# Two-layer graph network on one core: another semaphore gates each group's burst of gathers in the first layer

## The diff under test

The burst of gathers of group g waits until PE has finished the transposes of group g (`e_turned`), in place of the third unit of group g - 2 (`wmm`). For the first two groups there was no such wait before, and now there is one. `each_ring` gets a parameter `laps`, the number of rounds of the ring that are written out ahead of the loop; ACT's loop of the second layer now has two of them, and the others one as before.

```diff
-def each_ring(engine, count, body, ring=4):
-    for c in range(ring):
-        body(c, c, 0)
+def each_ring(engine, count, body, ring=4, laps=1):
+    for c in range(laps * ring):
+        body(c, c % ring, c // ring)
     assert count % ring == 0
-    with engine.Fori(0, (count - 2 * ring) // ring) as i:
+    with engine.Fori(0, count // ring - laps - 1) as i:
         for u in range(ring):
-            body(i * ring + (ring + u), u, i + 1)
+            body(i * ring + (laps * ring + u), u, i + laps)
     for u in range(ring):
         c = count - ring + u
         body(c, u, c // ring)
...
                 def gather(g, r, use):
                     pool.wait_ge(q["idx_ready"], g + 1)
                     need(pool, q["msg_ready"], g - RING + 1)
-                    need(pool, q["wmm"], 4 * (g - 2) + 3)
+                    pool.wait_ge(q["e_turned"], g + 1)
                     pool.sem_inc(q["gathers_begun"], 1)
                     for t in range(T):
                         pool.indirect_dma_start(
...
                     columns(g, s)
-                each_ring(a, G, body, RING)
+                each_ring(a, G, body, RING, 2)
                 total_out(G - 1, RING - 1)
                 rows_out(G - 1, RING - 1)
```

## The program it belongs to

```python
h = jnp.maximum(_layernorm(x), 0.0)
# first layer, edge_attr = edge_attr_16, HID = 256
hid = jax.nn.relu(edge_attr @ W1 + b1)                   # (E, 256)
w_edge = (hid @ W2 + b2).reshape(-1, 16, 16)
msgs = jnp.einsum('ei,eio->eo', h[src], w_edge)
aggr = jax.ops.segment_sum(msgs, dst, num_segments=12500)
out = aggr + h @ root + bias
x = x + relu(batchnorm(out) * gamma + beta)
h = jnp.maximum(_layernorm(x), 0.0)
# second layer, edge_attr = edge_attr_8
m = silu(jnp.einsum('ei,ej,ijh->eh', h[dst], edge_attr, W_msg_tp) * c1) @ W_msg_lin * c2
agg = jax.ops.segment_sum(m, src, num_segments=12500)
u = silu(jnp.einsum('ni,nh,ihk->nk', h, agg, W_upd_tp) * c3) @ W_upd_lin * c4
return x + h + u
```

## Where the time went without the edit

| | |
|---|---|
| time, median of 3 | 8827.98 us (8803.6 to 8840.02) |
| the profiled execution | 8860.82 us, span 8859.1 us |
| busy: PE, DVE, POOL, ACT | 83%, 73%, 64%, 50% |
| PE busy in tenths, 40 slices | 7 in nearly all of the first 28 (first layer), 9 in nearly all of the last 12 |
| granted PE clock | 0.8 in the first layer's slices, 0.9 or more behind it |
| POOL, gathers (line 703) | 3232 of 954 ns, 3082.3 us busy |
| PE, edge weights (line 813) | 12928 of 417 ns |
| DVE, product (line 877) and sum (line 884) | 1616 of 690 ns each, 1616 of 676 ns |

### One profiled run, no edit

How to read it: one execution, slowest core, us unless ns; L and a number is a source line. 1 busy time by engine, 2 the same in 40 slices (tenths; PEclk the granted TensorE clock), 3 DMA queues, 4 the chain that set the end, 5 groups by cost and what they waited for, 6 DMA issues and landing times. The chain is left out here.

```text
span 8859.1 us, 189093 instructions
## 1 busy us (share of the span) xinstructions
PE 7393.8 (83%) x52097; PEld 6326.6 (71%) x52097; DVE 6501.9 (73%) x16875; ACT 4441.1 (50%) x8258; POOL 5659.4 (64%) x4883
## 2 busy tenths in 40 slices
PE   5777777777777777777777778599999999999997
PEld 4555665656665566665555656499999999999996
DVE  5555665656665566665565656799999999999997
ACT  2333333333333333333333333478888877778874
POOL 4555555555555555555555556288888888878884
PEclk8888888888888888888888888799999999999999
DMA  2000000000000000000000001444444455554443
GB/s 45 14 14 14 15 15 15 15 14 15 15 15 14 14 15 15 15 15 14 14 14 14 15 14 29 94 73 75 74 74 75 73 73 73 73 72 73 75 73 55
DMA packets 702285, 335.45 MB, mean 38 GB/s; under 512 B 422862, under 2 KB 645928, under 8 KB 702256
## 3 DMA queue, kind: packets, MB, share of 16 engines
q0 software_dynamic: 336128, 66.50, 12.4%
q1 hardware_dynamic: 364946, 265.19, 11.9%
q10 hardware_dynamic: 1182, 3.44, 0.1%
HBM read 301.49 MB, written 33.15 MB: 38 GB/s over the span
## 5 line engine op out<-in xcount | busy, mean ns | idle before, releaser
L703 POOL DMA_INDIRECT xg<-gather_rows,idx x3232 | 3082.3, 954 | 2385.2 <-PE ps_w L813 1140.4
L813 PE MATMUL ps_w<-W2s,hT 128*128 128x256 f32 x12928 | 3432.4, 417 | 446.2 <-issue 418.2
L813 PEld LDWEIGHTS ps_w<-W2s,hT 128*128 128x128 f32 x12928 | 2707.9, 210 | 1131.7 <-issue 687.0
L1503 POOL DMA_INDIRECT sums<-total,row x1616 | 2545.4, 1575 | 564.9 <-issue 440.8
L1468 PE MATMUL ps_wide<-hot_col,placed 128*128 128x392 f32 x12928 | 2439.0, 346 | 15.8 <-issue 9.6
L742 ACT ACTIVATE hT<-ps_h,b1c 128x512 f32<-128x512 f32 x1616 | 1018.6, 681 | 2721.4 <-remote 2163.2
L1468 PEld LDWEIGHTS ps_wide<-hot_col,placed 128*128 128x128 f32 x12928 | 2317.7, 196 | 29.8 <-issue 22.9
L877 DVE TENSOR_TENSOR prod<-ps_w,xg 128x512 f32<-128x512 f32 x1616 | 1095.9, 690 | 1118.0 <-remote 560.8
L1401 ACT ACTIVATE square<-iota_col,minus_col 128x784 bf16<-128x784 int16 x1212 | 1060.5, 937 | 88.5 <-issue 66.1
L1306 DVE SCALAR_TENSOR_TENSOR placed<-ps_r,src_r,halves 128x512 fp32r<-128x512 f32 x1616 | 1096.9, 740 | 0.1
L884 DVE TENSOR_REDUCE msg<-prod 128x32 f32<-128x512 f32 x1616 | 1059.1, 676 | 0.0
(11 more groups left out here) (187 smaller groups left out, 4954.4 us busy)
## 6 DMA issues: line engine op xcount, KB each, us to landing
dst_row<-dst_rows SPq DMA_DIRECT2D x404, 256.0 KB
xg<-gather_rows,idx POOLq DMA_INDIRECT x3232
src_row<-src_rows SPq DMA_DIRECT2D x404, 128.0 KB
q_win<-q_rows SPq DMA_DIRECT2D x404, 96.0 KB
ea<-in_edge_attr SPq DMA_DIRECT2D x404, 64.0 KB
sums<-total,row POOLq DMA_INDIRECT x1616
e<-in_edge_attr SPq DMA_DIRECT2D x404, 32.0 KB
q_rows<-Q SPq DMA_DIRECT2D x13, 768.0 KB, 3.5
```

The source lines that it names most:

```text
L703: pool.indirect_dma_start(xg[r][:, t, :], None, k.rows, bass.IndirectOffsetOnAxis(ap=idx[r][:, t:t + 1], axis=0)).then_inc(xg_in[r][t], 16)
L813: last = pe.matmul(bank[:, w, :, :].rearrange("p i o -> p (i o)"), hT[half][:, j, col:col + P], k.W2[:, j, :], start=(j == 0), stop=(j == 1))
L1503: pool.indirect_dma_start(k.sums[t], bass.IndirectOffsetOnAxis(ap=row[r][:, t:t + 1], axis=0), total[r][:, t, :], None, compute_op=ALU.add ...
```

## Expected

It took the first layer to be bound by coupling between bursts and stalls without a visible releaser. A 250 us gain less a 140 us cost made 110 us less, 8720 us, 8 times in 10 between 8430 and 8980 us.

## Timing with the edit

New time over old: 0.9552, so faster.

The changed kernel takes 8452.47 us (median of 4, 8448.55 to 8466.78) against 8834.0 us of the kernel before in the same series. The medians are 382 us apart; the ratio is 0.9552, 95% interval 0.9505 to 0.9599, which is 4.5% less. The forecast was 110 us less.

A forecast was written before the change was run, and what follows sets the result against it.

The forecast's parts named there:

- quiet time: First layer: a later burst start leaves the other engines undisturbed just when PE and ACT start the next group.
- bursts that the forecast had set aside: First layer: groups where POOL comes late itself, not idle for PE; the forecast said nothing moves there.
- holds without a visible releaser: First layer: ACT's waits of 6.7 us, read as engines getting nothing to execute while a burst runs; an inference.
- the 109 of 223 bursts: First layer, 2000 to 5000 us: bursts where POOL was idle for PE, the only ones the change would move.
- A gain of a quarter: First layer: a quarter of ACT's 2.5 us surplus a group saved, 0.6 us x 404 = 250 us.
- A cost of 140 us: First layer: bursts end 1.4 us later in 109/223 of 404 groups, with half of that on the path.
- The other side: First layer: stalls last until a burst ends, so later starts cost 280 us, giving 9105 us; chance of slower 0.35.
- The second layer does not care: Second layer: PE is busy all the time, so ACT's extra written-out round should not matter; no size given.

## Review

### Why the forecast was right in its side and wrong in its size

The changed kernel takes 8452 us against 8834 us. **The main cause:** in the kernel before the third unit of edge weights, for which a burst of gathers waited, could be done 2.5 to 5.5 us before the burst ahead of it had ended, and then POOL often put the next burst right behind that one, after 0.3 to 2 us, where it otherwise pauses for about 2.6 us. That happened behind 98 of 401 bursts. During the second of two joined bursts PE, DVE and ACT came nearly to a stop: in one of 9.7 us PE was busy 2.6 us, DVE 2.5 us and ACT not at all. Of the 98 short pauses 84 were followed by a pause of POOL of 9.5 us on average, in which it waited for PE, which had fallen behind. The transposes end later in PE's order, so the new gate was never open 4 us ahead, in 400 groups, and every pause behind the first groups is 2.1 to 2.9 us. The pauses sum to 1041 us in place of 1496, the bursts to 43 us more, which makes 412 us; the spans differ by 408 us. Keeping the old semaphore and asking for its fourth unit, 1.8 us later, gave the same (8435 us, ratio 0.9501), and the new wait without the change to ACT's loop did too (8441 us), so it is the time at which the gate opens that counts. DVE's last part of the edge split as the gate, which let the bursts begin about 3 us ahead of the transposes' end with POOL's instructions as in the changed kernel, gave 10148 us.

That the side came out right was in part luck: later bursts did give the other engines quiet time, as forecast, but the gain came from bursts that the forecast had set aside.

Point by point, as the forecast put it:

- *No engine is near full in the first layer; what bounds it are holds without a visible releaser, tied to the bursts.* Right, and put down as an inference. With half of the gathers left out the holds were gone, PE was busy 98% of the time at its full clock and the kernel took 7155 us. The second half of each burst thus costs the changed kernel 8452 - 7155 = 1300 us, the lower clock that comes with it included.
- *The change moves only the 109 of 223 bursts for which POOL waited for PE; in the others POOL comes late itself and nothing moves.* This step failed. It took a wait that is over by the time POOL goes on for one without effect. The change acted just there: it took away the short pauses behind bursts during which the old gate had already opened. Most of the long pauses followed on them (84 of 95), and POOL's waits for PE went from 610.9 us in 3000 us to none. The list of waits shows the long pause and its releaser, but not the 0.3 us pause ahead of it that made it.
- *A gain of a quarter of what ACT waits more in a hold than it does for PE otherwise, 250 us.* Mis-sized. ACT's waits with no visible releaser fell from 1166.9 to 154.8 us in 3000 us. Not all of that is time won, since each group now has an ordinary wait for PE in its place (1263.9 us in place of 295.6); what was won is the 455 us in POOL's pauses.
- *A cost of 140 us, half of the bursts beginning 1.4 us later.* Did not come. It priced one burst, moved alone, and even that too low: POOL began 0.8 us behind its gate (3446.61 against 3445.82, the end of the third unit), so behind transposes that ended at 3448.00 this burst would have begun 2.2 us later, not 1.4. The whole ring of POOL, PE and ACT settled in another rhythm, in which no burst waits for PE and one begins every 12.5 us in place of 13.5 us on average. The cost that did come is the 43 us of slightly longer bursts.
- *The other side: every later start is paid in full, 9105 us.* Did not come, for the same reason. Slower kernels were found by opening the gate earlier (9389 us with no wait for PE, 10148 us with the wait for DVE's last part of the edge split), not later.
- *The second layer does not care for ACT's additional written-out round.* Right: 3302.5 us against 3306.9 us, and 3305.5 us without that round.

With the failed step mended, the sum can be read from the trace of the kernel before: take all pauses as 2.6 us, the mean of its 208 pauses between 2.05 and 4 us, and 403 x 2.6 = 1048 us stands against 1496 us, a gain of 450 us. That both short and long ones would become such pauses is known only from the runs.

### What to carry to other kernels

Where a burst of work of one engine slows all others, look at the pauses between bursts one by one, not only at the longest waits: a pause that is missing may be what makes the long one behind it. A gate that is open when its engine arrives can still matter by how early it opened, so look at the distribution of that lead before pricing a change of it. And before tuning the phase of such bursts, time them at half their length: here the choice between the transposes and DVE's last part of the edge split as the gate was worth 1700 us with eight gathers in a row and nothing with four, the other four left out.

### What the runs showed of the hardware

- A burst of 8 indirect gathers of 128 rows each (0.94 us each, 1.25 us apart, 9.8 to 9.9 us) lets PE, ACT and DVE run at first and then holds them. In the kernel before, in two bursts 0.3 us apart, PE's first gap of over 1 us with no visible releaser came 8.7 us behind the first one's start (3479.90 against 3471.22), and in the second burst its matmuls came singly, 1.4 to 2.8 us apart. Of the 89 times that ACT stood over 8 us ahead of a relu there, 84 ended in a pause between bursts. With bursts of 4 (4.7 us) no engine had such a hold. In the two bursts named the 16 DMA engines were busy 11% and 10% of the time, so it is not their bandwidth.
- What the held engines lack is not shown by any row. The Trainium skill, "Runtime: NRT & Kernel Launch", section "Instruction fetch mechanics", says that each sequencer fetches its instructions through a DMA queue of its own while it executes what it has. Engines that run on for some microseconds and then come drop by drop would fit a fetch that the gathers delay. The DMA record of the kernel before speaks against it: from 1000 to 5000 us, where there were holds all along, it has packets on two queues only, POOL's gathers and the loads of edge attributes:

```profile
q0 software_dynamic: 76049, 39.09, 7.4%
q1 hardware_dynamic: 42912, 19.55, 1.7%
```

The two queues of kind "instruction", with 29 packets in the whole span, have none in this stretch. Unless fetches went unrecorded there, the engines lacked something else, and what it was stays open.
- After a burst POOL itself paused for 2.1 to 2.9 us although its wait was over, unless its gate had opened early enough: in the kernel before, with the gate open 4 us or more ahead of the burst's end, 57 of 61 pauses were short (under 2.05 us), with less than 2.5 us, or a gate that opened only behind the end, 1 of 216. Between 2.5 and 4 us it was 39 of 123, but none of 91 in the changed kernel, so the lead is not all. Why it matters to an engine whose wait is over either way is not shown. It looks as if POOL, too, is woken late while its own burst runs; that is a guess.
- An early gate is not worse the earlier it opens. With ACT's indices as the last condition the bursts began 5.1 us ahead of the transposes' end, and a group took 14.8 us; with DVE's last part of the edge split they began about 3 us ahead, 16.7 us; with the third unit of weights a group took 13.5 us, with the fourth 12.4 us, with the transposes themselves 12.5 us.
